# Sorting the tokens of an eight-expert layer on the chip, in tiles of 128 rows

**Profiler page.** How to read it: one execution, slowest core, us unless ns; L and a number is a source line. 1 busy time by engine, 2 the same in 40 slices (tenths; PEclk the granted TensorE clock), 3 DMA queues, 4 the chain that set the end, 5 groups by cost and what they waited for, 6 DMA issues and landing times. The chain is left out here.

```text
span 1171.1 us, 13974 instructions
## 1 busy us (share of the span) xinstructions
PE 874.3 (75%) x4073; PEld 605.2 (52%) x4073; DVE 668.6 (57%) x1642; ACT 412.2 (35%) x818; POOL 183.9 (16%) x261
## 2 busy tenths in 40 slices
PE   2555334229999239889958688789899889989998
PEld 1454321118887116555645455555566566656664
DVE  2457465535555335766536566566666766755554
ACT  1221103326766123465422333343224333332222
POOL 0111376600000435341010100110001001000000
PEclk9775656669999656987968989899999998989999
DMA  7100015755666415545420000000000000000000
GB/s 265 44 9 1 18 44 165 242 176 156 193 190 171 124 32 147 169 141 147 136 111 1 9 3 8 9 10 1 0 1 10 0 10 18 1 10 0 10 1 10
DMA packets 85904, 81.73 MB, mean 70 GB/s; under 512 B 10139, under 2 KB 66259, under 8 KB 85587
## 3 DMA queue, kind: packets, MB, share of 16 engines
q1 hardware_dynamic: 81746, 72.60, 20.8%
q0 software_dynamic: 4096, 8.40, 2.5%
HBM read 52.56 MB, written 24.20 MB: 66 GB/s over the span
## 5 line engine op out<-in xcount | busy, mean ns | idle before, releaser
L1409 ACT ACTIVATE s<-ps 128x512 f32<-128x512 f32 x180 | 107.2, 596 | 294.7 <-PE ps L145 294.6
L1351 PE MATMUL ps<-h,d 128*128 128x512 f32 x360 | 188.3, 605 | 4.1 <-ACT sum_b L1432 3.5
L1455 DVE TENSOR_TENSOR h<-s,ps 128x512 f32<-128x512 f32 x180 | 122.8, 682 | 107.9 <-ACT s L1409 101.3
L1460 DVE TENSOR_TENSOR h<-h,ps 128x512 f32<-128x512 f32 (+1 forms) x160 | 109.9, 687 | 19.1 <-PE ps L1330 2.5
L1351 PEld LDWEIGHTS ps<-h,d 128*128 128x128 f32 x360 | 69.4, 194 | 23.3 <-ACT sum_b L1432 4.8
L1330 PE MATMUL ps<-wT,selh 128*128 128x512 f32 x97 | 72.2, 745 | 7.0 <-DVE h L1460 6.6
L705 POOL DMA_INDIRECT slot_in<-xn_all,r_dest x64 | 65.7, 1026 | 43.5 <-DVE r_dest L698 18.9
L210 POOL TENSOR_TENSOR ve<-mv,eps 128x4 f32<-128x4 f32 x24 | 4.8, 198 | 419.1 <-DVE mv L204 418.9
L1759 DVE TENSOR_REDUCE hl<-ps 128x4 fp32r<-128x512 f32 x64 | 43.9, 688 | 40.3 <-PE ps L1869 38.0
L221 ACT ACTIVATE xn<-x,nb,rs 128x128 f32<-128x128 f32 x96 | 39.5, 482 | 64.6 <-POOL nb L215 64.6
L1833 ACT ACTIVATE s<-ps 128x512 f32<-128x512 f32 x64 | 38.2, 596 | 67.8 <-PE ps L1883 65.7
(11 more groups left out here) (374 smaller groups left out, 1963.8 us busy)
## 6 DMA issues: line engine op xcount, KB each, us to landing
e_rgu<-in_w SPq DMA_DIRECT2D x32, 256.0 KB, 2.8
slot_in<-zero SPq DMA_DIRECT2D x16, 320.0 KB, 3.8
l_keys<-k SPq DMA_DIRECT2D x16, 256.0 KB, 2.3
l_values<-v9k SPq DMA_DIRECT2D x4, 1024.0 KB, 7.2
e_rdn<-in_w SPq DMA_DIRECT2D x32, 128.0 KB, 2.5
kd<-l_keys SPq DMA_DIRECT2D x64, 64.0 KB
d<-l_values SPq DMA_DIRECT2D x16, 256.0 KB, 3.8
qd<-q SPq DMA_DIRECT2D x64, 64.0 KB, 2.1
```

The source lines that it names most:

```text
L1351: pe.matmul(out[:], w[0:m, n * P:(n + 1) * P], k.h[p % line.SLOTS_H][0:m, :], start=first, stop=last, skip_group_check=True).then_inc(line ...
L1409: self.eng.activation(k.s[g][0:m, :], k.gu[g][0][0:m, :], ACT.Silu).then_inc(line.silu, 1)
L1455: v.tensor_tensor(hid, k.s[g][0:m, :], k.gu[g][1][0:m, :], ALU.mult).then_inc(line.gu_free, 1)
L1460: scaled = v.tensor_tensor(hid, hid, k.ps[5][0:m, :], ALU.mult)
```

**Starting point.**

| what | value |
|---|---|
| median of three runs | 1177.11 us (1172.04 to 1177.27) |
| profiled execution, its span | 1173.12 us, 1171.1 us |
| TensorE matmul busy | 874.3 us (75%) |
| VectorE busy | 668.6 us (57%) |
| ScalarE busy | 412.2 us (35%) |
| GpSimd busy | 183.9 us (16%) |
| TensorE busy, 600 to 650 us / 700 to 750 us | 35.23 / 37.31 of 50 us |
| TensorE busy, 1050 to 1100 us | 50.00 of 50 us |
| granted TensorE clock in those three | 0.78 / 0.86 / 1.00 |

**Task.**

```python
def _ffn(x, gw, uw, dw):
    return jax.nn.silu(x @ gw.T) * (x @ uw.T) @ dw.T
...
shared = _ffn(xf, shared_gate, shared_up, shared_down)
probs = jax.nn.softmax(xf @ gate_w.T, axis=-1)
topw, topi = jax.lax.top_k(probs, 2)
topw = topw / (topw.sum(-1, keepdims=True) + 1e-20)
comb = jnp.zeros((T, E), xf.dtype).at[jnp.arange(T)[:, None], topi].add(topw)
...
    return (acc + _ffn(xf, gw, uw, dw) * wcol[:, None], None)
...
x = x + jnp.tanh(g_ffn[3]) * (shared + routed)
```

**Change tried.** Layer 3's blocks leave the rounds. After each pair, VectorE and TensorE work out a slot for each of a token's two experts, with each expert's slots beginning on a multiple of 128; GpSimd scatters the normed rows to DRAM by indirect DMA, 16 transfers a pair. After the last pair, 62 tiles of 128 rows follow: 46 routed ones (23 a pair, the most that padding can need) and 16 shared ones. A routed tile's rows are loaded and transposed, TensorE reads the owner from SBUF into a register which selects the weights, the rows are now the stationary side and 352 columns of weights the moving side, h is transposed in three pieces for the down product, and the result is stored. GpSimd gathers the rows back, VectorE weights and adds them, and one store writes the whole output. The slot buffers are zeroed in layer 0 by ten more transfers. The host lays out the down weights in three overlapping parts of 118 rows.

```diff
...
 E3, K3 = 8, 2
 FF3 = 352
-M3 = (128, 128, 96)
+KEEP3 = 118
+AT3 = (0, 117, 234)
+PAIR = 2 * T
+T3 = (PAIR * P * K3 + E3 * (P - 1)) // P
+S3 = T3 * P
 W3C = 2 * FF3
 HEADS, HD = 16, 8
+ZERO3 = -(-S3 // (SLOTS // 16))
...
+            for i in range(ZERO3):
+                for rows in d.rows3:
+                    sp.dma_start(rows[i * n:(i + 1) * n, :].rearrange("(p r) d -> p (r d)", p=P),
+                                 k.zero[:]).then_inc(s.zeroed3, 16)
...
 ROUNDS = (
-    ((GATE, (0, 0, 0, 0, 0, 0, 0, 0)),
-     (GATE, (1, 3, 1, 1, 1, 1, 0, 1)),
-     (SUM1, (1, 1, 1, 1, 1, 1, 1, 0, 1, 0, 0, 1)),
-     (SUM1, (1, 1, 1, 1, 1, 1, 1, 0, 1, 0, 0, 1)),
-     (SUM2, (1, 1, 1, 1, 1, 1, 1, 1, 0, 1)),
-     (SUM2, (1, 2, 1, 2, 2, 1, 1, 1, 1, 1))),
-    ((GATE, (2, 2, 2, 2, 1, 1, 1, 2)),
-     (GATE, (2, 3, 2, 1, 1, 1, 1, 2)),
-     (SUM1, (2, 1, 1, 2, 2, 2, 1, 1, 1, 1, 0, 1)),
-     (SUM1, (2, 1, 1, 2, 2, 2, 1, 1, 1, 1, 0, 1)),
-     (SUM2, (2, 1, 1, 2, 2, 1, 1, 1, 1, 1)),
-     (SUM2, (2, 1, 1, 2, 2, 1, 1, 1, 1, 1))))
+    (GATE, (0, 0, 0, 0, 0, 0, 0, 0)),
+    (GATE, (1, 3, 1, 1, 1, 1, 0, 1)),
+    (SUM1, (1, 1, 1, 1, 1, 1, 1, 0, 1, 0, 0, 1)),
+    (SUM1, (1, 1, 1, 1, 1, 1, 1, 0, 1, 0, 0, 1)),
+    (SUM2, (1, 1, 1, 1, 1, 1, 1, 1, 0, 1)),
+    (SUM2, (0, 0, 0, 0, 0, 0, 0, 0, 0, 0)))
...
 def block_order():
-    order, third = [], []
...
+            for pair in range(PAIRS) for n in range(1, 5) for b in [SHARED] + list(range(SHARED))]
...
-            if l == 0:
-                v.tensor_tensor(cw, cw, each(k.r2[:]), ALU.mult)
-            else:
-                twice = lambda x: x.unsqueeze(3).to_broadcast([P, T, E3, 2])
-                v.tensor_tensor(k.c16[:].rearrange("p t (e r) -> p t e r", r=2), twice(cw), twice(each(k.r2[:])), ALU.mult)
+            if l == 2:
+                v.tensor_scalar(k.r2[:], k.r2[:], k.tg[:, 7:8], None, ALU.mult)
+                v.drain()
+            v.tensor_tensor(cw, cw, each(k.r2[:]), ALU.mult)
         v.drain().then_inc(self.ready, 1)
         fill("weights")
-        part.waiting = (c, l)
...
+class Route3:
...
+    def vector(self, v, pair):
+        k, r = self.k, self.k.r3
+        at = slice(pair * PAIR, (pair + 1) * PAIR)
+        mask, gates = k.m3[:, at, :], k.c3[:, at, :]
+        flat = lambda a: a.rearrange("p t n -> p (t n)")
+        n = PAIR * E3
+        reset = k.const[:, C_R8:C_R8 + n]
+        v.tensor_copy(r.bits[:, 0:n], flat(mask))
...
+        v.tensor_tensor_scan(flat(r.cum[:]), reset, flat(r.tot[:]), 0.0, ALU.mult, ALU.add)
...
+        v.tensor_tensor(r.pre[:], r.pre[:], mask, ALU.mult)
+        v.drain()
+        v.wait_ge(self.ranked, pair + 1)
+        ranks = k.ps[7][:, 0:n].rearrange("p (t n) -> p t n", n=E3)
+        counts = k.ps[7][:, n:n + E3]
...
+        v.tensor_tensor(r.cum[:], counts.unsqueeze(2).to_broadcast([P, E3, PAIR]),
+                        k.const[:, C_FULL:C_FULL + PAIR].unsqueeze(1).to_broadcast([P, E3, PAIR]), ALU.is_gt)
+        v.drain()
+        v.reduce_sum(r.count[:], r.cum[:], axis=AX.X)
...
+        for i in range(K3):
+            v.scalar_tensor_tensor(r.eq[:], r.pre[:], i + 1.0, r.slot[:], ALU.is_equal, ALU.mult)
+            v.drain()
+            v.reduce_sum(r.sl[:, i, :], r.eq[:], axis=AX.X)
+            v.drain()
+        v.tensor_copy(k.index3[:, :, at], r.sl[:]).then_inc(self.placed, 1)
+        v.tensor_tensor(r.past[:], k.const[:, C_TILE:C_TILE + T3].unsqueeze(2).to_broadcast([P, T3, E3]),
+                        r.end[:].unsqueeze(1).to_broadcast([P, T3, E3]), ALU.is_ge)
+        v.drain()
+        v.reduce_sum(r.owner[:], r.past[:], axis=AX.X)
+        v.drain()
...
+        v.drain().then_inc(self.mapped, 1)
+        for i in range(K3):
+            v.scalar_tensor_tensor(r.eq[:], r.pre[:], i + 1.0, gates, ALU.is_equal, ALU.mult)
+            v.drain()
+            v.reduce_sum(k.gate3[:, i, at], r.eq[:], axis=AX.X)
+            v.drain()
...
+    def tensor(self, pe, pair):
+        k, bits, n = self.k, self.k.r3.bits, PAIR * E3
+        pe.wait_ge(self.masked, pair + 1)
+        pe.matmul(k.ps[7][:, 0:n], k.ub[:, 0:P], bits[:, 0:n], start=True, stop=False)
+        pe.matmul(k.ps[7][:, 0:n], k.ub[:, P:2 * P], bits[:, n:2 * n], start=False, stop=True)
+        pe.matmul(k.ps[7][:, n:n + E3], k.ub[:, P:2 * P], bits[:, 2 * n:2 * n + E3], start=True, stop=True)\
+            .then_inc(self.ranked, 1)
...
+    def scatter(self, g, pair, first, end):
+        k = self.k
+        g.wait_ge(self.placed, pair + 1)
+        for i in range(first, end):
+            t, n = pair * PAIR + i // K3, i % K3
+            g.indirect_dma_start(
+                out=self.d.rows3[pair][:, :], out_offset=bass.IndirectOffsetOnAxis(ap=k.index3[:, n, t:t + 1].bitcast(U32), axis=0),
+                in_=k.xn3[:, t, :], in_offset=None).then_inc(self.sent[pair], 16)
...
+class Tiles:
...
+        self.owner = {}
...
+    def steps(self, step):
+        for i in range(-2, len(self.order) + 2):
+            step(i)
...
+    def added_at(self, i):
+        if PAIRS == 2 and T3 + 7 <= i < T3 + 7 + PAIR * K3:
+            return i - T3 - 7
+        if 2 * T3 + 7 <= i < 2 * T3 + 7 + PAIR * K3:
+            return i - 2 * T3 - 7 + PAIR * K3
+        return None
+    def add(self, v, m):
+        k, b = self.k, m % len(self.got)
+        t, n = m // K3, m % K3
+        v.wait_ge(self.got[b], 16 * (m // len(self.got) + 1))
+        v.scalar_tensor_tensor(k.x[:, t, :], k.got3[b][:], k.gate3[:, n, t:t + 1], k.x[:, t, :], ALU.mult, ALU.add)
+        v.drain().then_inc(self.added, 1)
...
+    def vector(self, v):
+        k, order = self.k, self.order
+        def low(i):
+            r = self.routed(i)
+            if r is not None:
+                b = r % len(k.xh3)
+                v.wait_ge(self.hi, r + 1)
+                v.tensor_tensor(k.xl3[b][:], k.ps[4 + r % 2][:, 0:P], k.xh3[b][:].bitcast(F32), ALU.subtract).then_inc(self.lo, 1)
+        def product(i):
+            v.wait_ge(self.silu, i + 1)
+            if i >= 2:
+                v.wait_ge(self.h_turned, i - 1)
+            v.tensor_tensor(k.h3[i % 2][:], k.s3[i % 2][:], k.gu[i % 2][1][:, 0:FF3], ALU.mult).then_inc(self.h_ready, 1)
+        def take(i):
+            kind, t = order[i]
+            bank = k.ps[6 + i % 2][:, 3 * P:4 * P]
+            v.wait_ge(self.out, i + 1)
+            if kind == "routed":
+                b = t % len(self.stored)
+                if t >= len(self.stored):
+                    v.wait_ge(self.stored[b], 16 * (t // len(self.stored)))
+                v.tensor_copy(k.out3[b][:], bank).then_inc(self.out_read, 1)
...
+                v.scalar_tensor_tensor(k.x[:, t, :], bank, k.tg[:, 7:8], k.x[:, t, :], ALU.mult, ALU.add).then_inc(self.out_read, 1)
+                v.drain()
+        def step(i):
+            low(i + 2)
+            if 0 <= i < len(order):
+                product(i)
+            if i >= 2:
+                take(i - 2)
+            if self.added_at(i) is not None:
+                self.add(v, self.added_at(i))
...
+        for m in range(2 * PAIR * K3):
+            if m not in [self.added_at(i) for i in range(-2, len(order) + 2)]:
+                self.add(v, m)
+        v.drain().then_inc(self.done, 1)
...
+        def high(i):
+            r = self.routed(i)
+            if r is not None:
+                act.wait_ge(self.turned, r + 1)
+                act.activation(k.xh3[r % len(k.xh3)][:], k.ps[4 + r % 2][:, 0:P], ACT.Copy).then_inc(self.hi, 1)
+        def silu(i):
+            act.wait_ge(self.up_ready, i + 1)
+            act.activation(k.s3[i % 2][:], k.gu[i % 2][0][:, 0:FF3], ACT.Silu).then_inc(self.silu, 1)
+        def copy_h(i):
+            act.wait_ge(self.h_turned, i + 1)
+            act.activation(k.hT3[i % 2][:], k.ps[6 + i % 2][0:KEEP3, 0:3 * P], ACT.Copy).then_inc(self.hT, 1)
...
+            high(i + 2)
+            if 0 <= i < len(order):
+                silu(i)
+            if 1 <= i <= len(order):
+                copy_h(i - 1)
...
+        def turn_rows(i):
+            r = self.routed(i)
+            if r is not None:
+                pe.wait_ge(self.loaded[r % len(self.loaded)], 16 * (r // len(self.loaded) + 1))
+                if r >= 2:
+                    pe.wait_ge(self.lo, r - 1)
+                pe.transpose(k.ps[4 + r % 2][:, 0:P], k.rows3[r % len(k.rows3)][:], k.ident).then_inc(self.turned, 1)
+        def up(i):
+            kind, t = order[i]
+            if i >= 2:
+                pe.wait_ge(self.h_ready, i - 1)
+            if kind == "routed":
+                b = t % len(k.xh3)
+                pe.wait_ge(self.route.mapped, t // T3 + 1)
+                self.owner[i] = pe.value_load(k.owner3[0:1, t:t + 1], min_val=1, max_val=E3)
+                base = self.owner[i] * W3C
+                pe.wait_ge(self.lo, t + 1)
+                xh, xl = k.xh3[b][:], k.xl3[b][:]
+            else:
+                base, (xh, xl) = 0, (x[:, t % T * P:(t % T + 1) * P] for x in k.xb[t // T])
```

(200 more changed lines are left out.)

122 lines of the change are left out of this document (57 added, 65 removed).

**Estimate beforehand.** Bound by a chain of small operations between engines in the rounds, then by full TensorE: rounds with routing end at 1007 us, tiles 143, reads 23, waits and clock 10, end 10; span 1193, median 1197 us, range 1158 to 1245.

**Outcome.** New time over old: 0.9736, so faster.

The changed kernel takes 1145.66 us (median of four runs, 1140.24 to 1146.86) against 1176.62 us; the ratio is 0.9736, 95% interval 0.9696 to 0.9776. It is faster by 2.6%, where 1197 us and slower was forecast. The profiled execution took 1144.76 us and its span is 1142.9 us.

The account below looks back on a forecast made before the run.

Parts of the forecast that it names:

- The step that failed: Routed tiles on TensorE: each waits for a register read, half of 1.03 us taken, 23 us for 46.
- The tiles' own work: After the last pair: 62 tiles of passes, down pieces and transposes at 2.3 us each, together 143 us.
- waits and clock: Stretch of 62 tiles: 10 us added on top of the tiles' work and the register reads.
- The rounds: First norm to first tile: two pairs without blocks, 384 us from 601, with routing after each, ending at 1007 us.
- The routing: After each pair: some 36 dependent small operations at about 0.3 us, 11 us a pair.
- A bare first pair: First pair without its 13 last-round blocks: last round from 33.7 to about 22 us, pair some 192 us.
- the blocks inside the rounds cost less than their work: Rounds before the change: 61 of 108 blocks (267 us of TensorE in all) sit in a partly free chain.
- The adds and the store: End of the kernel: the last adds and a whole-output store add about 10 us.
- The 6 us that the prediction added from span to median: Whole kernel: median taken 6 us above the span, as before; span near 1193 us, median near 1197 us.
- The other side: Tile stretch: tiles back to back, register reads hidden behind queued products, about 1163 us; faster by over 0.5% given 0.25.
- A block's price: Layer 3's dense blocks: 2.47 us each of a full TensorE, 267 us for 108.

**Why the prediction was wrong.**

**The main cause of the gain.** Sorting cuts the last expert layer from 260.4 us of dense blocks (measured with all 108 blocks behind bare rounds) to 135.7 us of tiles, 124.7 us less. Against that, the kernel gives up what the blocks inside the rounds hid: with the blocks taken out of the rounds and nothing sorted, the span rose from 1171.1 to 1241.2 us, by 70.1 us. The way from the first norm to the layer's first product is 394.2 us in the changed kernel and 372.6 us (603.26 to 975.83 us) in that dense run, 21.6 us more; the end after the last product is 6.4 us longer (11.3 against 4.9 us). So 124.7 - 21.6 - 6.4, and 1.6 us of an earlier start of the stage, make 98.3 us less than the dense run, and 98.3 - 70.1 is the 28.2 us by which the span fell (1171.1 to 1142.9 us).

**Where the 21.6 us are.** Each of the two routings lasts 7.35 us, but they do not cost the same. At the end of the first pair, from its last norm to the next, the changed kernel takes 4.9 us more than the dense run (22.74 against 17.88 us). From the last norm of the second pair to the first product it takes 14.6 us more (23.25 against 8.62 us): the dense blocks start while VectorE still works out the token weights, but the first tile waits until VectorE is through with the second routing, which it does not need. The 2.1 us that are left are the rounds themselves; in the changed kernel and three variants of it, whose code there is the same, the first pair took from 170.7 to 177.4 us up to its last norm. To put the first tiles ahead of the second routing was not tried.

**The step that failed: putting the register read on TensorE's path.** The prediction charged half a microsecond for each of 46 reads, 23 us, since no row priced one. The price was about right and the place wrong. With three reads a tile instead of one, the mean period of a routed tile rose from 2.21 to 3.19 us, 0.49 us for each further read, and the kernel took 1194.11 us. With the owner fixed when the program is built, so that nothing is read, the stretch of tiles only fell from 135.7 to 131.8 us: one read a tile costs 0.085 us on average, not 0.5.
This was not the only step, and alone it did not turn the forecast. The forecast span of 1193 us missed by 50.1 us: the reads are 19.1 of them (23 to 3.9 us), the tiles' own work and waits 21.2 (153 to 131.8 us) and the rounds 11.8 (406 to 394.2 us), less 2 us for the end and a later start. With the reads right and the rest as forecast the span would have come to 1174 us, still above the 1171.1 us before.

**The tiles' own work was charged too high.** The 62 tiles were put at 2.3 us each and 10 us for waits and clock, 153 us. Without reads they take 131.8 us, 2.13 us each with the first and last tile's overhang. The parts that the prediction named (0.95 us of passes, 0.6 to 0.8 of down product, 0.5 of transposes, which no row priced) add up to 2.05 to 2.25 us, and 2.3 was put down; measured are 1.04 for the passes, 0.59 for the down product, 0.32 for the transposes of h and some 0.1 for that of the rows. Little of the 10 us for waits and clock came: the granted clock in the stretch of tiles was 0.98, with TensorE busy 132.3 of 135.7 us, against 0.60 in the bare last round ahead of it (950 to 1000 us, busy 19.6 of 50 us).

**The rounds were nearly right.** Two pairs with routing were put at 406 us and took 394.2. The routing is 7.35 us, not 11: its small operations follow each other at 0.25 to 0.3 us, but there are 26 in a row and not 36, and TensorE's part of it passes beside VectorE. A bare first pair was put at 192 us and took 193.4 us in the dense run (603.26 to 796.61 us). That the blocks inside the rounds cost less than their work was right: the 61 blocks are 147 us by their share of the 260.4, an estimate, and moving them to the end lengthened the span by 70.1 us, so about half of their work was hidden.

**The adds and the store** were put at 10 us and took 11.3. The 6 us that the prediction added from span to median make 1199 us with its 1193, not 1197; the changed kernel's median is 2.8 us above its span.

**The other side.** The prediction's way to the other side, tiles back to back with the reads hidden behind queued products, is what happened. It gave 1163 us and not 1146 because it kept 2.3 us a tile and 406 us for the rounds with their routings.

**A block's price.** The prediction's 2.47 us for a dense block came from a block with a spread product; one without takes 2.25 us. This made the 267 us for 108 blocks a little high (260.4 measured), and changed no verdict.

**What to carry to other kernels.**

Work that fills gaps of a latency-bound chain is cheap work: 108 dense blocks would cost 260 us in a row, but the 61 in the gaps, some 147 us of it, hid 70 us, so a change that halves the work gained only 28 us. A register read is to be priced by what is queued ahead of it: here one read of at least half a microsecond per 2.1 us of products was nearly free, and three were not. What an engine does in program order ahead of a stage belongs to the way to that stage, needed there or not: the second routing held up tiles that did not use it. When a term has no row, it pays to ask first whether it lies in the instruction stream or on the array; a term that may be hidden belongs in the range, not in the sum.

**What was not expected of the hardware.**

- TensorE's read of a word from SBUF into a register took at least 0.49 us of its instruction stream here (two more reads lengthened a tile by 0.98 us), and its idle time is booked on the semaphore wait that follows (VectorE's low part), or on "issue".
- A transpose of 128 float32 rows costs a tile some 0.1 us in the full stream (2.07 us for a routed tile without a read, 1.96 for a shared one, which has no such transpose), and the three of h 0.32 us, though each record is 0.27 us long. The distance of 0.03 us from its start to the next is not its cost; the rest stands in the distance ahead of it.
- The tile form is no cheaper per row than the dense blocks: a shared tile is 1.96 us, so 16 tiles for each of nine experts would be 144 x 1.96 = 282 us by estimate, against 260.4 us measured for the blocks. The gain is in doing 62 tiles and not 144.
